# First router's logits from the upper and lower halves of the tokens, low halves made earlier

## What was changed

The copy to xTf goes, and its wait with it. The logits of a tile are now two fp32 products into the same PSUM columns, one with xTH and one with xTL, both read as fp32. They wait for the low halves (xl3) instead of for the copies (xt3). On VectorE the low halves of chunks 3 to 9 move to earlier places in the order.

```diff
@@ front_vector
             residual3(dve, 11)
+            low_halves3(dve, 3)
             stats3(dve, f, 10)
             stats3(dve, f, 11)
+            low_halves3(dve, 4)
+            low_halves3(dve, 5)
             keep_logits(dve, 0)
             dve.wait_ge(lg3, 1)
             d = Steps(dve, dve3b)
             choose(d, 0, 0)
+            low_halves3(dve, 6)
             choose(d, 0, 1)
-            low_halves3(dve, 3)
-            low_halves3(dve, 4)
+            low_halves3(dve, 7)
             choose(d, 0, 2)
+            low_halves3(dve, 8)
             choose(d, 0, 3)
-            low_halves3(dve, 5)
+            low_halves3(dve, 9)
             weigh(d, 0)
-            for n in range(6, CHUNKS):
+            for n in range(10, CHUNKS):
                 low_halves3(dve, n)
@@ copies3
             act.wait_ge(tr3, n + 1)
-            if n >= 2:
-                act.wait_ge(lm3, n - 1)
-            nc.scalar.activation(xTf[n % 2][:], turn_bank(n)[:, :CH], ACT.Copy)
             nc.scalar.activation(xTH[:, CH * n:CH * (n + 1)], turn_bank(n)[:, :CH], ACT.Copy).then_inc(xt3, 1)
@@ logits3
-            pe.wait_ge(xt3, n + 1)
-            for t in range(3):
-                last = nc.tensor.matmul(logits_of(n)[:, t * E2:(t + 1) * E2], xTf[n % 2][:, t * P:(t + 1) * P],
-                                        rt2[:], start=True, stop=True)
+            pe.wait_ge(xl3, n + 1)
+            for t in tiles3(n):
+                o = logits_of(n)[:, (t - 3 * n) * E2:(t - 3 * n + 1) * E2]
+                at = slice(t * P, (t + 1) * P)
+                nc.tensor.matmul(o, xTH[:, at].bitcast(F32), rt2[:], start=True, stop=False)
+                last = nc.tensor.matmul(o, xTL[:, at].bitcast(F32), rt2[:], start=False, stop=True)
             last.then_inc(lm3, 1)
```

## What the kernel has to compute

```python
x = x + L0_conv(_ln_c(x), ...)            # mixing, ends in a product with out_w
t = _to_tokens(x)                         # 4608 x 128
t = t + L0_ffn(_ln_t(t), ...)
# in L0_ffn, x_flat is the normalised t:
shared_out = silu(x_flat @ shared_gate) * (x_flat @ shared_up) @ shared_down
probs = softmax(x_flat @ router, axis=-1)            # router: 128 x 8, the logits of the change
topk_scores, topk_idx = top_k(probs, 2)
combine[n, topk_idx] = topk_scores
gate = silu(einsum('nd,edh->enh', x_flat, W_gate)); up = einsum('nd,edh->enh', x_flat, W_up)
routed_out = einsum('ne,end->nd', combine, einsum('enh,ehd->end', gate * up, W_down))
# the second layer (attention over 576 tokens, then 16 experts with capacity) follows
```

## Baseline

| | before |
|---|---|
| time, median of 3 runs | 398.16 us |
| time of the profiled execution | 399.59 us |
| its span in the profile | 397.7 us |
| mean granted TensorE clock | 0.927 of full |
| TensorE matmul busy | 340.3 us (86%) |
| VectorE busy | 273.5 us (69%) |
| ScalarE busy | 152.9 us (38%) |
| GpSimd busy | 172.8 us (43%) |
| transposes of chunk 0 begin | 56.97 us |
| last logits begin / first product of the expert stage begins | 78.18 / 80.72 us |

### Profiler output for the unedited kernel

How to read it: one execution, slowest core, us unless ns; L and a number is a source line. 1 busy time by engine, 2 the same in 40 slices (tenths; PEclk the granted TensorE clock), 3 DMA queues, 4 the chain that set the end, 5 groups by cost and what they waited for, 6 DMA issues and landing times.

```text
span 397.7 us, 6268 instructions
## 1 busy us (share of the span) xinstructions
PE 340.3 (86%) x2044; PEld 287.6 (72%) x2044; DVE 273.5 (69%) x882; ACT 152.9 (38%) x339; POOL 172.8 (43%) x190
## 2 busy tenths in 40 slices
PE   4995478989999999999899999988897974999870
PEld 4985357987778888878699999987896633964420
DVE  4846799634738657676758687666839593579996
ACT  2213049932333333433545547646546301420000
POOL 5850144024577755754146602001355771017873
PEclk9999699559999999999969999999999687999996
DMA  8951179273334544530001111010010115841335
GB/s 192 269 159 30 31 275 423 80 158 79 80 89 93 117 106 91 130 81 2 13 20 37 39 40 25 14 37 2 15 48 15 46 46 192 299 159 53 112 93 158
DMA packets 29787, 39.28 MB, mean 99 GB/s; under 512 B 4566, under 2 KB 25143, under 8 KB 29500
## 3 DMA queue, kind: packets, MB, share of 16 engines
q1 hardware_dynamic: 25244, 32.05, 29.3%
q0 software_dynamic: 1728, 3.54, 2.8%
q10 hardware_dynamic: 2784, 3.29, 2.4%
HBM read 22.92 MB, written 12.93 MB: 90 GB/s over the span
## 4 chain that ended last, share of the span: by engine, by line
PE 56%; DVE 10%; POOL 10%; ACT 7%; issue 5%; DMA 3%; ACTq 0%; POOLq 0%; SPq 0%; DVEq 0%
PE ps L939 9%; PE ps L1947 7%; PE ps L911 5%; PE ps L912 5%; PE ps L913 5%; POOL xn L1354 4%; PE ps L2097 3%; PE ps L1915 2%; POOL wide L1354 2%; PE ps L1927 2%; POOL slots L1322 2%; PE ps L753 2%; ACT xn L700 2%; PE ps L2109 1%; DVE mx L1407 1%
## 5 line engine op out<-in xcount | busy, mean ns | idle before, releaser
L863 POOL TENSOR_TENSOR xe_all<-wide,wstage 128x384 f32<-128x384 f32 x48 | 48.5, 1012 | 55.3 <-ACT wstage L1027 45.8
L1027 ACT ACTIVATE wstage<-ps 128x384 f32<-128x384 f32 (+1 forms) x60 | 29.2, 489 | 68.3 <-PE ps L913 64.9
L1947 PE MATMUL ps<-V,wide 128*128 128x129 f32 x400 | 52.2, 279 | 0.0
L1070 DVE TENSOR_TENSOR xe_all<-ps,xe_all 128x384 f32<-128x384 f32 x48 | 26.5, 555 | 35.9 <-POOL xe_all L863 31.9
L911 PE MATMUL ps<-wide,gu_w 128*128 128x384 f32 x108 | 48.0, 444 | 1.7 <-DVE xe_all L1066 1.4
L1947 PEld LDWEIGHTS ps<-V,wide 128*128 128x128 f32 x400 | 49.1, 194 | 0.1
L939 PE MATMUL ps<-xe_all,wd 128*128 128x384 f32 x120 | 48.8, 490 | 0.0
L162 POOL TENSOR_TENSOR rstd<-sm,neg_half 128x9 f32<-128x9 f32 x10 | 18.0, 1805 | 70.8 <-DVE sm L156 56.9
L1991 PE MATMUL ps<-ew,xTd 128*128 128x512 f32 x72 | 37.4, 657 | 3.6 <-DVE R L1656 3.5
L1656 DVE SCALAR_TENSOR_TENSOR R<-ps,dense_w,R 128x128 f32<-128x128 f32 x144 | 38.3, 342 | 1.2 <-PE ps L1991 1.1
L1322 POOL DMA_INDIRECT slots<-xn,sidx x27 | 26.3, 974 | 26.2 <-DVE sidx L1533 19.0
(11 more groups left out here) (266 smaller groups left out, 751.3 us busy)
## 6 DMA issues: line engine op xcount, KB each, us to landing
wide<-combine_w SPq DMA_DIRECT2D x22, 384.0 KB, 5.5
slots<-xe_all SPq DMA_DIRECT2D x7, 768.0 KB, 14.4
xe_all<-slots SPq DMA_DIRECT2D x16, 192.0 KB, 4.1
slots<-wide ACTq DMA_DIRECT2D x16, 192.0 KB, 2.7
xall<-in_x SPq DMA_DIRECT2D x8, 288.0 KB, 6.5
out<-R SPq DMA_DIRECT2D x9, 192.0 KB, 2.2
Q<-sQK SPq DMA_DIRECT2D x8, 144.0 KB, 2.3
K<-sQK SPq DMA_DIRECT2D x8, 144.0 KB, 2.5
```

The costliest lines, as they stand in the source:

```text
L863: nc.gpsimd.tensor_tensor(t4[v % 2], cB[c % 2][:, of_expert(u), :], s4[u % 2], ALU.mult).then_inc(t_ok, 1)
L1027: nc.scalar.activation(s4[u % 2][:r], bank[u % 2][:r, :CH], ACT.Silu).then_inc(s_ok, 1)
L1947: last = nc.tensor.matmul(bank[6 + k // 3][:, k % 3 * (C + 1):(k % 3 + 1) * (C + 1)], PT[n % 2][:, jk, i0:i0 + P], V[n % 2][:, jk, :], sta ...
```

## Forecast, written ahead of the run

TensorE was taken to bound 70 us to the expert stage; logits ending at 71 + 17.3 + 4.4 = 92.7 us against 80.9 gave about +12 us, less about 1 us absorbed: net +11 us, 409.2 us, range 402 to 413.

## On the chip

The kernel now needs 4.4% more time.

| | before | after |
|---|---|---|
| time, median of 6 runs | 397.90 us | 413.87 us |
| lowest and highest | 392.86 to 399.42 | 411.65 to 416.64 |
| ratio of after to before | | 1.0441, 95% interval 1.0392 to 1.049 |
| span of the profiled execution | 397.7 us | 412.3 us |
| mean granted clock of it | 0.927 | 0.903 |

The change makes the kernel 16.0 us slower. The time lies outside the predicted range (402 to 413), on the side that was forecast.

A forecast was written before the change was run, and what follows sets the result against it.

The forecast's parts named there:

- TensorE bounds the part, so added products lie on the path: From 70 us until the expert stage TensorE is busy 5.00 of 5.00 us; all of about +12 us lies on the path.
- The removed ScalarE copy shortens only the part before about 68 us: Dropping the copy helps only before about 68 us, where ScalarE is busy 5.00 of 5.00 us; no separate size given.
- A chunk's added products cost 1.08 us at half clock: Logits stage: a chunk's products go from 1.08 to 2.16 us, the whole chunk from 1.81 to 2.89 us.
- forecast 21.7 us: From chunk 4's logits to the stage's end: 8 chunks of logits at 2.16 and 6 of transposes at 0.73, 17.3 + 4.4 us.
- The clock falls as before, near 70 us: Assumption in the logits stage that the granted clock drops to 0.50 near 70 us, as in the old kernel.
- forecast 71 us: Estimated time TensorE reaches chunk 4's logits, after mixing output and low-half waits; old kernel said to start chunk 5's then.
- More 8-column products do not hold the clock up: Logits stage: TensorE, fully busy with 8-column products at 0.50, did not regain the clock, so more should not hold it up.
- The start of the expert stage absorbs about 1 us: Expert stage start, which had some waits on other engines, takes up about 1 us, turning about +12 into +11 us.
- The rival named in the forecast: TensorE's denser work from 62 us keeps full clock; stage ends near 85 us (+4), 397.7 us in all; no own chance.

## Review

### Why the forecast had the side and the main cost right and came out 5 us too low

The main cause of the 16.0 us (397.90 to 413.87 us) is the doubled number of 128 x 8 logits products on TensorE, which is the engine that sets the pace of most of this stage. The changed kernel with only the second of its two products left out took 402.5 us; its ratio to the kernel before is 1.0096 in place of 1.0441, so that product is worth about 3.45% or 13.7 of the 16 us (the two ratios are of two series, each with its own runs of the kernel before). The old kernel with nothing changed but each logits product issued twice took 405.0 us in one run and 411.8 to 413.0 us in three, beside 397.1 us for the kernel before. By the length of the stage, from the first transposes to the first expert product, in one trace each, the parts nearly add up (3.8 + 13.1 = 16.9 of 17.5 us):

| kernel | stage, us | more than before |
|---|---|---|
| before | 23.8 | |
| new order of VectorE alone | 25.3 | 1.6 |
| order, wait for low halves and no copy, but one product | 27.5 | 3.8 |
| old kernel, each logits product twice | 36.9 | 13.1 |
| the change | 41.3 | 17.5 |

The forecast was 409.2 us, +11 us, from these steps:

- **TensorE bounds the part, so added products lie on the path.** Right. In the changed kernel its chain runs from transposes to logits without a gap from 70.6 us to the expert stage. That ScalarE and VectorE had room in the old kernel held only from 75 us on; from 70 to 75 us they were busy 5.00 and 4.72 of 5.00 us.
- **The removed ScalarE copy shortens only the part before about 68 us.** It shortened nothing that can be seen: in the changed kernel ScalarE is idle in this stretch (busy 1.64 of 5.00 us from 65 to 70 us) and waits for TensorE. With one product per tile and no copy the stage was still 3.8 us longer than before, since the logits now wait for VectorE's low halves (0.45 to 1.23 us at a time). No run took the copy away alone.
- **A chunk's added products cost 1.08 us at half clock.** Mis-sized; they cost 3 x 0.43 = 1.29 us. The 1.08 us stood in the old kernel's chain of waits for the six records of three products, behind transposes that overlapped the first of them. Its last logits, twelve records in 2.49 us, already said 0.42 us a product. From the logits of chunk 4 to the expert stage this made 23.8 us (73.89 to 97.64) instead of the forecast 21.7 us: +2.1 us, 0.2 us of it for the transposed weights of the choice, which the sum left out.
- **The clock falls as before, near 70 us.** This is the step that failed most. It fell at about 62.4 us, 7 us earlier. The logits of chunk 4 began at 73.9 us instead of the forecast 71 us: +2.9 us, and from 62.4 us on all work up to them ran at half clock. The 71 us were an estimate, in which the waits for low halves (measured: 0.45, 0.56 and 0.47 us) were named but not priced, so what the clock alone has of the 2.9 us is not shown. They were also set beside a misread place: at 70.7 us the old kernel began the logits of chunk 6, not 5, and those of chunk 4 at 66.4 us. With the fall 2.2 us later, at 64.6 us, and without those waits, the old kernel with doubled products had its expert stage start at 93.7 us.
- **More 8-column products do not hold the clock up.** Right: in the changed kernel the clock stayed at 0.50 from 63 to 98 us, while TensorE, busy in all but 0.5 us, did only transposes, 8-column products and two mixing outputs. But the forecast did not ask whether they make it fall earlier. In the old kernel the four mixing outputs, 128 columns wide, began 1.9 to 2.1 us apart, the last at 63.3 us, and the clock fell at 69.6 us. With the old kernel's products doubled they began 2.3 to 2.8 us apart, and it fell at 64.6 us, with TensorE busy 5.00 of 5.00 us from 60 to 65 us. With one product per tile and the waits for low halves they began 1.7 to 3.2 us apart, and it fell at 64.4 us. In the changed kernel, with both, it fell at 62.4 us. So doubled products went with an earlier fall, and so did the new waits without them (the new order alone left it at 69.6 us). With 72 unused products of 384 and 336 columns put between the logits, the clock stayed at 1.00 through the whole stage, waits for low halves of 0.44 and 0.79 us included, and the stage took 36.0 us in place of 41.3 us. So the work put on TensorE in this stage decides whether the clock falls there. How the earlier fall divides between narrow work and waits is not shown, nor how far it varies from run to run of one kernel.
- **The start of the expert stage absorbs about 1 us.** It did not; TensorE's wait there is 1.02 us in both kernels, since ScalarE's table load and the first hidden product follow the last logits wherever they are. The expert stage starts 16.9 us later and the medians are 16.0 us apart, so that about 1 us is missing in the end is luck for this term.

The two differences account for the whole miss at the start of the expert stage: 92.7 + 2.9 + 2.1 = 97.7 us; it was 97.64 us. The rival named in the forecast, that denser work keeps the full clock and the time ends at 397.7 us, did not come: TensorE was busy 5.00 of 5.00 us from 65 to 70 us, and the clock stood at 0.50.

On the transposes the Trainium skill, page "TensorE: Matmul & The Clock Gate", section "Part 4: PE-mode transpose", says that transpose-mode work does not count as busy in the way other matmuls do for the clock. The trace of the changed kernel is in line with that, since the mix of transposes and 8-column products went from 70 to 98 us without regaining the clock, but no run here separates the transposes from the narrow products.

What stays open is how the 17.5 us divide between the bare added products and the clock. In the changed kernel a product takes 0.23 us at full clock ((59.78 - 58.42) / 6), so 36 added ones would be 8.2 us if nothing else changed. An estimate from the kernel with the unused products goes further: its tiles start 0.75 to 0.79 us apart within a chunk, against 2 x 0.23 = 0.45 us for the two logits products alone, so the unused ones cost 11 to 12 us of its 36.0 us. Without them, at full clock, the changed stage would take 24 to 25 us, near the 23.8 us of the old one, which itself ran at half clock from 69.6 us on. Such a kernel was not tried.

### What to carry to other kernels

Adding narrow matmuls to a stage that TensorE bounds can cost more than their number times their time at full clock: here 36 products of 0.23 us would be 8.2 us, and doubling them in the old kernel made the stage 13.1 us longer, most of it at half clock. Before saying when the clock falls, ask what the added work and the added waits do to the stretch ahead of the old fall. When a term goes into a sum many times, take it from the longest unbroken run of the same instruction, not from a row whose first member hides behind another. Taking copies off an engine need not gain anything when the wait for them is replaced by one for another engine.

### What the runs showed of the hardware

- Unused work made a stage faster: 72 added fp32r products of 336 or 384 columns shortened it from 41.3 to 36.0 us by keeping the granted clock at 1.00.
- A 128 x 8 fp32 product took 0.23 us at full clock and 0.43 us at half, though it streams only 8 columns. Its two weight loads lasted 192 ns each at the one and 333 ns each at the other, more in sum than the product's own time, so they overlap.
- The clock came back 9.4 and 9.2 us after the expert products began (80.7 to 90.1 us before, 97.6 to 106.8 us after), across a wait of 1.02 us in each. In the three other kernels where it had fallen this took 7.6 us (one product per tile), 8.4 us (old kernel, products doubled) and 8.4 us (new order alone).
- How long the clock stands at half is not the same in every run of a kernel: four runs of the old kernel with doubled products had mean granted clocks of 0.907 to 0.931 and took 413.0 to 405.0 us.
